# FFN, attention, FFN on eight cores: score matmuls issued once, and a weight matrix loaded in halves

## The edit

W_fc is loaded in two column halves with a semaphore each, and the first FFN's block 0 waits for the second half only at its 17th group of columns. The two score matmuls of a head pair are issued once where they were issued twice, into the same banks.

```diff
-    for dc in range(DC):
-        P.emit("G", lambda E, dc=dc: E.dma_start(
-            out=WB[:, dc * FF: dc * FF + FF],
-            in_=wfcT[dc * 128:(dc + 1) * 128, :]), inc=("g_wfc", 16))
+    for h in range(2):
+        for dc in range(DC):
+            P.emit("G", lambda E, dc=dc, h=h: E.dma_start(
+                out=WB[:, dc * FF + h * 2048: dc * FF + (h + 1) * 2048],
+                in_=wfcT[dc * 128:(dc + 1) * 128, h * 2048:(h + 1) * 2048]),
+                inc=("g_wfc" if h == 0 else "g_wfcb", 16))
...
                 P.wait("A", "g_wfc", 16 * DC)
+                P.wait("A", "g_wfcb", 16 * DC)
...
-            if tag == "f1":
-                P.wait("T", "g_wfc", 16 * DC)
-            else:
+            if tag == "f2":
                 P.wait("T", "g_wfc2", 16 * DC)
             for fc in range(FCN):
                 par = fc % 2
+                if tag == "f1" and tb == 0 and fc in (0, 16):
+                    P.wait("T", "g_wfc" if fc == 0 else "g_wfcb", 16 * DC)
...
-                    for rep in range(2):
-                        P.emit("T", lambda E, pc=pc, qt=qt, jb=jb, N=N, bA=bA:
-                               E.matmul(PB[bA][:, 0:N],
-                                        qs_t(pc, qt * 128, 128, 0, 64),
-                                        kt2_t(jb * 512, N, 0, 64),
-                                        start=True, stop=True,
-                                        skip_group_check=True))
-                        P.emit("T", lambda E, pc=pc, qt=qt, jb=jb, N=N, bB=bB:
-                               E.matmul(PB[bB][:, 0:N],
-                                        qs_t(pc, qt * 128, 128, 64, 64),
-                                        kt2_t(jb * 512, N, 64, 64),
-                                        start=True, stop=True,
-                                        skip_group_check=True),
-                               inc=("t_s", 2) if rep == 1 else None)
+                    P.emit("T", lambda E, pc=pc, qt=qt, jb=jb, N=N, bA=bA:
+                           E.matmul(PB[bA][:, 0:N],
+                                    qs_t(pc, qt * 128, 128, 0, 64),
+                                    kt2_t(jb * 512, N, 0, 64),
+                                    start=True, stop=True))
+                    P.emit("T", lambda E, pc=pc, qt=qt, jb=jb, N=N, bB=bB:
+                           E.matmul(PB[bB][:, 0:N],
+                                    qs_t(pc, qt * 128, 128, 64, 64),
+                                    kt2_t(jb * 512, N, 64, 64),
+                                    start=True, stop=True), inc=("t_s", 2))
```

## What the kernel has to compute

```python
x = x + 0.5 * ffn(layernorm(x), W_fc, W_proj)
x = x + attn(layernorm(x), gamma, Wq, Wkv, Wo)
x = x + 0.5 * ffn(layernorm(x), W_fc, W_proj)

def ffn(x, W_fc, W_proj):          # 1024 -> 4096 -> 1024
    h = square(relu(x @ W_fc.T))
    y = h @ W_proj.T
    ...                            # 5 steps of a spiking neuron on y; mean of the spikes

def attn(x, gamma, Wq, Wkv, Wo):   # 16 heads of 64, one shared K and V, causal
    q = (layer_norm(x, gamma) @ Wq) * 64 ** -0.5
    k, v = split(x @ Wkv)
    return softmax(causal(q @ k.T)) @ v @ Wo
```

## The kernel as it stood

| | |
|---|---|
| time, two runs | 2233.67 and 2308.97 us, median 2271.32 us |
| the profiled execution, its own time | 2231.04 us |
| its span, slowest core | 2229.5 us |
| busy: PE, VectorE, ScalarE | 1543.8, 790.5, 622.8 us |
| score matmuls L726 and L732 | 640 each, 241.3 and 246.6 us busy |
| exponentials L757 | 640, 390.3 us busy |
| ScalarE waiting in attention for score matmuls | 136.2 us |
| ScalarE waiting in attention for the mask | 101.6 us |
| PE waiting in attention for the transpose DMA | 33.7 us |
| PE waiting in the first FFN for W_fc | no such wait |
| PE's first FFN matmul | at 136.39 us |

### Profiler output for the unedited kernel

The page is one execution under the profiler, slowest core; times in us unless marked ns, Lnnn a source line. Parts: engine busy times, 40 slices in busy tenths (PEclk is TensorE's granted clock), DMA queues, the critical chain, the costliest instruction groups (busy, mean ns, idle before and its releaser), DMA issues.

```text
span 2229.5 us, 22251 instructions; the slowest of 8 cores (2216.8 to 2229.5 us)
## 1 busy us (share of the span) xinstructions
PE 1543.8 (69%) x6884; PEld 588.5 (26%) x6884; DVE 790.5 (35%) x1530; ACT 622.8 (28%) x1644; POOL 73.8 (3%) x143
## 2 busy tenths in 40 slices
PE   0367759999973465455665665666494999999992
PEld 0023224444430121111111111111141444444441
DVE  0331047181626544433222111011135226454526
ACT  0311012120203000345655665666303202020200
POOL 1000100000020000000000000000100000000000
PEclk9979879999987778655655665656697899999996
DMA  9615931303041101044556576465832031323221
GB/s 214 127 47 152 206 76 32 130 21 131 20 130 11 27 17 20 17 79 86 108 98 116 102 121 128 92 122 111 141 121 86 10 114 62 123 76 118 81 109 57
DMA packets 314644, 202.62 MB, mean 91 GB/s; under 512 B 288266, under 2 KB 288394, under 8 KB 302242
## 3 DMA queue, kind: packets, MB, share of 16 engines
q1 hardware_dynamic: 293586, 104.28, 22.5%
q0 software_dynamic: 19792, 88.52, 14.4%
q10 hardware_dynamic: 1152, 8.39, 1.2%
HBM read 125.76 MB, written 25.25 MB: 68 GB/s over the span
## 4 chain that ended last, share of the span: by engine, by line
PE 50%; DVE 15%; DMA 13%; ACT 11%; issue 5%; another core or an unknown queue 3%; DVEq 1%; POOL 0%; ACTq 0%; SPq 0%; POOLq 0%
PE pb L436 18%; PE pb L382 14%; ACT WB L757 10%; DMA WB<-WB 7%; PE pb L647 5%; DVE acc L330 4%; PE pb L530 3%; PE pb L808 3%; PE pb L726 2%; DMA Q<-wprojT 2%; DMA R_t<-r_d 1%; ACT Q L388 1%; DVEq L59 1%; PE pb L225 1%
## 5 line engine op out<-in xcount | busy, mean ns | idle before, releaser
L382 PE MATMUL pb<-Q,WB 128*128 128x512 bf16 x2048 | 459.6, 385 | 78.6 <-DVE Q L358 51.3
L436 PE MATMUL pb<-HB,Q 128*128 128x512 bf16 x2048 | 451.0, 383 | 44.6 <-DMA Q<-wprojT 29.9
L757 ACT ACTIVATE WB<-pb,ncb 128x512 bf16<-128x512 f32 (+3 forms) x640 | 390.3, 623 | 259.3 <-PE pb L732 136.2
L726 PE MATMUL pb<-WB,Q 64*128 64x512 bf16 (+3 forms) x640 | 241.3, 483 | 198.9 <-ACT WB L757 193.2
L388 ACT ACTIVATE Q<-pb 128x512 bf16<-128x512 f32 x256 | 152.7, 597 | 752.4 <-PE pb L382 666.5
L382 PEld LDWEIGHTS pb<-Q,WB 128*128 128x128 bf16 x2048 | 199.9, 99 | 337.1 <-issue 110.5
L436 PEld LDWEIGHTS pb<-HB,Q 128*128 128x128 bf16 x2048 | 200.8, 99 | 294.8 <-issue 60.7
L732 PE MATMUL pb<-WB,Q 64*128 64x512 bf16 (+3 forms) x640 | 246.6, 492 | 0.0
L391 DVE TENSOR_TENSOR HB<-Q 128x512 bf16<-128x512 bf16 x256 | 105.0, 424 | 194.5 <-ACT Q L388 187.3
L742 DVE TENSOR_TENSOR pb<-pb,tri 128x128 f32<-128x128 f32 x256 | 76.7, 299 | 227.3 <-PE pb L732 212.4
L726 PEld LDWEIGHTS pb<-WB,Q 64*128 64x128 bf16 x640 | 46.5, 102 | 393.6 <-issue 390.9
(11 more groups left out here) (89 smaller groups left out, 794.2 us busy)
## 6 DMA issues: line engine op xcount, KB each, us to landing
Q<-wp POOLq DMA_DIRECT2D x56, 1024.0 KB, 5.1
X<-xin SPq DMA_DIRECT2D x8, 1024.0 KB, 38.1
WB<-wfcT POOLq DMA_DIRECT2D x8, 1024.0 KB, 47.9
Q<-wprojT POOLq DMA_DIRECT2D x32, 256.0 KB, 13.1
wp<-Q SPq DMA_DIRECT2D x8, 1024.0 KB, 8.6
wf<-WB ACTq DMA_DIRECT2D x8, 1024.0 KB, 18.7
WB<-wf POOLq DMA_DIRECT2D x8, 1024.0 KB, 19.8
xout<-X SPq DMA_DIRECT2D x32, 256.0 KB, 2.4
```

The lines of the kernel that those rows point to most:

```text
L382: P.emit("T", lambda E, par=par, dc=dc, fc=fc: E.matmul(PB[par][:], wfc_t(dc, fc), xn_t(dc)[:], start=(dc == 0), stop=(dc == DC - 1)), inc ...
L436: st=st, sp=sp: E.matmul(PB[dc][:], wpe_t(par, fcl, dc), h_t(fc), start=st, stop=sp), inc=mark)
L726: E.matmul(PB[bA][:, 0:N], qs_t(pc, qt * 128, 128, 0, 64), kt2_t(jb * 512, N, 0, 64), start=True, stop=True, skip_group_check=True))
L757: b=(bA, bB)[hl], pc=pc, g=g, po=po: E.activation(p2_t(par, pc, hl, N), PB[b][:, 0:N], AF.Exp, bias=ncb[:, pc:pc + 1], scale=1.0, accum_ou ...
```

## Measured

The edit saved 1.5% of the run time.

The kernel after the change took 2215.52 us as the median of its runs, and before the change 2238.61 us. The ratio of undisturbed executions is 0.9852, with a 95% interval of 0.9803 to 0.9901: about 33 us (22 to 44) less. In some executions one die ran at a lower granted clock; those are left out of the ratio, and they weigh on both medians. The profiled execution took 2192.57 us against 2231.04 us, 38.5 us less.

A forecast was written before the change was run, and what follows sets the result against it. ScalarE was taken to pace units off the diagonal, matmul, mask, exp those on it, and the transpose DMA a second loop. Of 51 us about 25 stayed, less 10 for the clock: about 15 below 2233, 2218 us, range 2188 to 2262.

The forecast's parts named there:

- The load in halves: Loading wfcT in halves: first FFN matmuls wait for layernorm statistics, not weights, so worth about nothing.
- The saving inside the units: Attention's score loops: at most 0.6 us in each of 24 units off the diagonal, 1.3 in each of 16 on it.
- The 0.4 us at each unit's start: Attention: the repeated matmul pair ahead of a unit's first exp, 0.38 us, counted as 40 x 0.4 us before losses.
- The transpose loop: Attention: transpose DMA (11.81 us) awaits the previous attention-times-V; quicker scores become DMA waits, leaving about 25 of 51 us.
- The clock: Granted clock, 0.60 before, drops to the lower level; attention-times-V and small scale matmuls on the path lose an estimated 10 us.
- strongest adverse case: Duplicates keep the clock up; without them 272 V matmul pairs each 0.2 us longer, 50 us, some 2280; slower by over 2%: 0.10.
- 51 us before losses: Attention's summed saving before transpose waits and clock: 24 x 0.6 + 16 x 1.3 + 40 x 0.4 us.

## Review

### Why the time fell by 33 us where 15 were forecast

The main cause is double. Issuing the scores once shortened attention's units by 25.0 us, and loading W_fc in rows of half the length let x arrive about 22 us earlier, which brought the first FFN matmul forward by 15.5 us. With the scores once and W_fc loaded whole, the units took 658.4 us against 683.7 before, and the first FFN matmul stayed at 122.3 us; with the scores twice and W_fc in halves (and transposes cut to half their size) it started at 107.2 us. These are means of the 8 cores of one profiled execution each; by the ratio over more executions the slowest core gained 33 us (22 to 44). The time lay inside the forecast range, but only one of the two gains was forecast, and the 15 us given for it are the remainder of errors that cancel in part.

**The load in halves was said to be worth nothing: wrong.** The step was "nobody waits for the weights, so their load does not matter". The first half is right: no FFN matmul waited for W_fc, before or after (the first one started at 125.54 us on the slowest core, not at the forecast's 136.39, which is the eighth; nothing hangs on it). But the kernel's first 73 us were one wait for x, and x came through the same 16 DMA engines as W_fc. With whole rows of 16 KB, x had 5.95 MB in the first 50 us; with pieces of 8 KB, 8.36 MB. The packet records of core 4 show the turns: from 15 to 35 us, 271 rows of W_fc went with 266 of x, with half rows 414 with 415, with quarter rows 512 with 514. The last transfer of x landed 68.5 us after its issue, then 46.8 us, and with pieces of 4 KB 39.1 us (core 4). Served piece for piece, x's 8 MB pass while W_fc reads 16, 8 or 4 MB, that is in 24, 16 and 12 parts of time: 68.5, 45.7 and 34.3 us. The first step fits, the second falls short by 5 us. Sixteen transfers again, but with whole rows on half the partitions, left x at 64.8 to 69.0 us on the 8 cores. The Trainium skill, "DMA: Bandwidth & Descriptors", section "Queues, rings and completion order", says that a DMA engine takes turns between the queues it has work for, and "drains a whole packet" of one before it switches. By that rule the queue with the larger packets gets more bytes, and the row counts agree if each queue's turn holds as many rows as the other's; how many rows one turn holds, no run here shows.

**What was lost on the way.** x came some 22 us earlier and the FFN only 15.5. The layernorm statistics go through DRAM in transfers of a few KB, and these now fall into the time when the weights are still loading. On core 4 x came 22.4 us earlier and the first FFN matmul 15.2. Of the 7.2 us between, 2.7 were lost before the last write of the statistics was issued (an earlier write of 5.42 us is now waited for), 3.6 in that write itself (4.76 us instead of 1.15), and 0.9 in reading back (3.76 instead of 2.88). With W_fc in four column quarters x was 8 us earlier again and the FFN 1.2.

**The saving inside the units: right in kind, measured a third lower.** The forecast took 16 x 1.3 us on the diagonal and 24 x 0.6 off it, 35 us. Measured were 12.6 and 11.5 us, 24.1. Off the diagonal a unit saved 0.48 us instead of 0.6. For 512 keys the diagonal loop was forecast well, 3.3 us for two chunks and 3.26 measured, but with fewer keys a removed matmul pair saves less: 1.33 us per unit at 512 keys, 0.37 at 128, in the mean 0.79 and not 1.3. This is the term that was mis-sized.

**The 0.4 us at each unit's start: next to nothing arrived.** Before losses the forecast counted 16 us for it (its net figure kept none of them). The gaps between the exponentials of one unit and the next summed to 242.2 us before and 242.3 after on core 4 (243.0 and 241.8 in the mean of the 8 cores). With the transposes cut to half their size, the gaps came to 220.5 us with the scores twice and 211.3 with them once: 9 us of the 16 exist, and they are lost to the transpose DMA as long as that is whole. PE's waits for it rose from 33.6 to 44.4 us.

**The transpose loop: there, but it took 9 us and not 26.** The forecast let the wait for the transpose DMA take all 16 us at the starts and, of what a full unit saves inside, 0.4 of 0.6 us, 10 us in all. It took 9 us, all at the starts; the units off the diagonal kept 0.48 us each inside, and 0.49 with half transposes. With the scores once on the diagonal alone, 8.4 of the 25.0 us stayed, where the forecast would have had 20. With half the transpose the removal of the second scores was worth 33.9 us instead of 25.0, so the loop costs 9 us.

**The clock: the level moved as forecast, the price did not come.** The granted clock of 1000 to 1500 us fell from 0.60 to 0.56. The 10 us set against it did not show: 544 V matmuls had a mean of 623 ns before and 627 after on core 4, 2 us of busy time in all, and the eight small transposing matmuls of each query block 393 and 395 ns. Nearly all of them ran at the lower level, 1.2 GHz, before as well: by the granted clock at their starts 533 of the 544, at 628 ns, and 538 after; the other 11 took 380 ns. 16 of them, two side by side, took 3.63 us in both. The duration that did grow is that of the 512-wide score matmuls, from 529 to 550 ns; what that costs on the path is inside the 25.0 us. So the forecast's strongest adverse case, duplicates that keep the clock up for the V matmuls, 50 us, was wrong too.

In sum, the forecast's 25 us of gain in attention before the clock matches the measured 25.0 because the 51 us before losses were 17 too many (33.9 measured with half the transpose) and the 26 taken off for the transpose loop were 17 too many as well (9 measured); with the 10 us for the clock it came out at 15. The two errors of 17 us cancel by luck. The load that was not forecast added 15.5.

### What to carry to other kernels

Before a load is called free because nobody waits for it, look at what else is in the DMA queues at that time: if an engine waits for a transfer that shares the engines with it, the length of the bulk load's row pieces decides how much of the time that transfer gets, and small transfers on the way (here the statistics) pay for the crowd. When work is taken out of a loop, split the saving by where it lies, inside the stage of the busiest engine and at its edges. What lies at an edge can vanish in another loop, here the single scratch area's transpose, and a kernel with that other loop shortened shows how much.

### What the runs showed of the hardware that was not expected

- Two queues that fill the 16 DMA engines shared them row for row: 271 rows beside 266, 414 beside 415, 512 beside 514 in 20 us on core 4. With W_fc's rows of 16 KB, 8 KB and 4 KB beside 8 KB rows of x, x's 8 MB landed after 68.5, 46.8 and 39.1 us.
- A 2 to 8 KB transfer that took 1.2 to 2.9 us on idle engines took 4.8 to 7.9 us while a bulk load filled them.
- Busy time of an exponential is no measure of its pace. In a unit off the diagonal of the kernel after, the rows of ScalarE grow while their starts keep a pitch of 0.66 us:

```profile
1265.77 0.68 ACT L756 ACTIVATE WB<-pb,ncb 128x512 bf16<-128x512 f32 x1
...
1269.75 0.72 ACT L756 ACTIVATE WB<-pb,ncb 128x512 bf16<-128x512 f32 x1
...
1275.04 0.77 ACT L756 ACTIVATE WB<-pb,ncb 128x512 bf16<-128x512 f32 x1
```

  From 1265.77 to 1275.04 us are 14 exponentials, 0.66 us each. The mean duration of the 512-wide ones rose from 689 to 715 ns, and the stage got no slower for it.
- From 1000 to 1500 us the granted clock fell by 0.04, and the V matmuls and the small matmuls of each query block grew by 4 and 2 ns only: 533 of the 544 V matmuls had run at 1.2 GHz before (628 ns, against 380 ns at 2.4 GHz).
